# TensorE runs identity matmuls ahead of the first tile's transposes

## The chip, the cores and the metric

One core of one Trainium2 chip runs the whole program. The metric is the device time of one execution in microseconds (us). Three executions of the kernel before took 2296.65, 2305.95 and 2307.74 us; their median, 2305.95 us, is the time before.

## What the reference computes

The input is `x`, 32 sequences of 256 tokens with 128 channels, float32. Four layers follow one another, each added to its input:

```
x = x + attn_a(layernorm(x))     # 16 heads of 8 over all 256 tokens; q, k, v and out each a product of
                                 # a 128x32 basis and 32x128 weights amp*cos(phase)
x = x + ffn(layernorm(x))        # 8 experts, the best 2 of them weighted, 128->256->128, relu, layernorm
x = x + attn_b(layernorm(x))     # 8 heads of 16 in windows of 32 tokens, layernorm, gelu MLP 128->512->128
x = x + ffn(layernorm(x))        # the same experts and weights again
```

## The kernel before, in words

The 8192 tokens are cut into 16 tiles of 512 tokens. The layers are called A, F1, B and F2. A pipeline of ten passes (`PASSES`) runs parts of several tiles at once. Passes 0 to 4 and 6 to 9 are written out, and pass 5 (`LOOP`) is the body of a loop that runs 11 times. Each pass holds three lanes of steps (attention A, attention B, the experts). A planner (`lay_out`) merges them into one fixed order of steps for each engine, from estimated costs. The engines then run their orders and wait on semaphores. Every instruction of an engine goes out in that order, so a step that waits holds back everything behind it on its engine.

The steps that matter here:

- Pass 0 has only the statistics and the normalization of tile 0 for A (`stats`, `norm`, on VectorE with one step on GpSimd). TensorE has no step in it.
- Pass 1 is the first pass of TensorE and has one tile in it, so there is little to overlap. It has three `turn` steps: `("turn", A, 0)`, which transposes the normalized tokens `A_y`; `("turn", A, 1)`, which transposes the output of the attention heads; and `("turn", F1, 0)`, which transposes `F_y`, the input of the experts. Each is four transposes of 128x128 against the identity (line 1223, in `turn_blocks`) into a bank of `one`. ScalarE copies the result (line 884, `A_hi`, `F_hi`), VectorE forms the remainder (line 1089, `A_lo`, `F_lo`), and TensorE multiplies both with weights (line 1217, `split_product`).
- Before a `turn`, TensorE waits for `tok_ready` (the normalized tokens, line 1064) or for `o_normed` (the attention output, line 1133), and for its bank to be free.
- Once only, in pass 1, further waits are hooked in ahead of steps by `every_pass` (the `setup` dictionary): `ident_there` waits for the identity's load (issued at line 738) ahead of `("turn", A, 0)`, and `all_there` for the weights ahead of `("turn", F1, 0)`.
- While TensorE waits at the start, VectorE makes the angles of the A weights (lines 966 to 968, 976 to 983) from the loaded phases, in its own fixed order among the steps of tile 0. ScalarE follows with the sine (line 864) and the weights (lines 866, 868).
- `acc` is the bank in which the experts' outputs are summed (lines 1420 and 1428). Its first use is in pass 2.
- SyncE issues the loads: `x_in` (line 734) once per tile, the identity (line 738), the weights (lines 739 to 751).

The hook that the change extends:

```
if n < 2 and step in setup:
    setup[step]()
if name in do:
    do[name](Place(t, lag(step), slots, before, PASSES[n]), s, *args)
```

Of the kernel before, what the change touches and what calls it, by code (L numbers as in the profile page):

```python
# [17 lines left out]
P = 128  # L18
# [71 lines left out]
A, B, F1, F2 = "A", "B", "F1", "F2"  # L90
# [322 lines left out]
def merged(lanes, ends):  # L413

    at, order = [0] * len(lanes), []
    while any(at[n] < len(lane) for n, lane in enumerate(lanes)):
# [11 lines left out]
          (A, "next F1", F1, "B start", "B end", F2, "F2 end"), (F1, "B start", "B end", F2, "F2 end"),  # L428
          ("B end", F2, "F2 end"), ("F2 end",))
LOOP = 5  # L430


def lanes_of(running):

    a = [*(STREAM[A][CUT[A]:] if A in running else ()), *(STREAM[A][:CUT[A]] if "next A" in running else ())]
    b = [*(STREAM[B][CUT[B]:] if "B end" in running else ()), *(STREAM[B][:CUT[B]] if "B start" in running else ())]
    return a, b, [*ffn_lane(running)]


@functools.cache  # L440
def schedule(n):

    orders, slots, before, state = lay_out(lanes_of(PASSES[n]), schedule(n - 1)[3] if n else None)
    if n == LOOP:
        held = {slot: key for slot, (key, _) in state[3].items()}
        for step, holders in before.items():
            (key, old), = holders
            if old:  # L450
                also = held[user_of(step), slots[step]]
                before[step] = tuple(dict.fromkeys(((key, True), (also, True))))
    return orders, slots, before, state


def lag(step):

    name, s, *args = step
    if s in (A, B):
        return (0 if s == A else 2) - (step in STREAM[s][:CUT[s]])  # L460
    if s == F1:
        early = name in ("turn", "lo", "logits", "route", "gates") or name in ("stats", "norm") and args[0] == 0
        return 0 if early or name in ("hidden", "gate") and args[0] < AHEAD else 1
    return 3 if name == "ffn_out" or name in ("stats", "norm") and args[0] == 1 else 2
# [36 lines left out]
def hybrid_kernel(nc, x, split_raw, wave_phase, wave_amp, direct_w, bias_rows, consts, out):  # L501
# [3 lines left out]
    with ExitStack() as ctx:  # L505
# [3 lines left out]
        def ps(name, shape):  # L509
            return ctx.enter_context(nc.psum_tensor(name, shape, F32))  # L510
# [84 lines left out]
        acc = ps("acc", [P, TILE])  # L595
# [19 lines left out]
        def c_col(name, n=1):  # L615
            at = CONST[name] - (2 * SPAN if CONST[name] > CONST["mask"] else 0)
            return const[:, at:at + n]
# [10 lines left out]
        ident = c_col("ident", P)  # L628
# [59 lines left out]
        def every_pass(eng, engine, do, setup={}):  # L688


            def one_pass(n, t):
                orders, slots, before, _ = schedule(n)
                for step in orders[engine]:
                    name, s, *args = step
                    if n < 2 and step in setup:
                        setup[step]()
                    if name in do:
                        do[name](Place(t, lag(step), slots, before, PASSES[n]), s, *args)

            for n in range(LOOP):  # L700
                if n in setup:
                    setup[n]()
                one_pass(n, n - 1)
            with eng.Fori(LOOP - 1, tiles - 1) as t:
                one_pass(LOOP, t)
            for n in range(LOOP + 1, len(PASSES)):
                one_pass(n, tiles + n - LOOP - 2)

# [500 lines left out]
        def _(pe):  # L1209
            mm = nc.tensor.matmul  # L1210
# [221 lines left out]

            def ident_there():
                pe.wait_ge(ident_loaded.sem, 16)

            def basis_there():
                pe.wait_ge(basis_ready.sem, 1)
# [4 lines left out]
            def all_there():  # L1442
# [5 lines left out]
                            "score": score, "values": values, "o_turn": o_turn, "attn_out": attn_out, "gelu": gelu,  # L1448
                            "gelu_out": gelu_out, "logits": route_logits, "hidden": hidden, "gates": gates_turn,
                            "mix": mix, "expert_out": expert_out},  # L1450
                       {("turn", A, 0): ident_there, ("proj", A, 0): basis_there, ("proj", A, 2): wave_there,
                        ("turn", F1, 0): all_there, 2: all_there})


# [88 lines left out]
```

## Time and profile before

| what | value |
|---|---|
| executions timed | 2296.65, 2305.95, 2307.74 us |
| median | 2305.95 us |
| the profiled execution's own time | 2299.34 us |
| its span, first to last instruction | 2297.5 us |
| mean granted TensorE clock | 0.945 |
| TensorE busy | 2087.4 us, 91% of the span |
| VectorE busy | 1407.4 us, 61% |
| ScalarE busy | 1098.3 us, 48% |
| GpSimd busy | 886.7 us, 39% |

The profiled execution takes 1.84 us more than its span. The granted clock is a share of full speed: 1.00 is 2.4 GHz and 0.50 is 1.2 GHz. Busy time of TensorE is modelled at its ends, so the distance from the start of one matmul to the start of the next is the better price of one. A mark `x4` in a row of the timeline or of the chain means four instructions merged; their start and their time together stand ahead. In brackets stands the idle time before the instruction and what ended it.

### The profile page before, as it was taken

The page shows a single profiled execution, that of the slowest core. Times are in us where ns is not written, and L with a number is a line of the kernel's source. Part 1 is how long each engine was busy: PE and PEld are TensorE (multiplying, and loading weights), DVE is VectorE, ACT ScalarE, POOL GpSimd, SP SyncE. Part 2 cuts the span into 40 slices and gives each one's busy share as a digit, 9 for nine tenths or more (in the row PEclk, how much of TensorE's full clock was granted, in tenths as well). Part 3 has the DMA queues.
Part 4 walks back from the last instruction along what each step waited for, and adds up shares of the span by engine and source line. Part 5 has one row for each costly group of instructions (what it writes and reads, how often), then busy time and mean ns, then how long its engine had stood idle before and what let it go on. Part 6 is the DMA issues. An engine that isn't in the chain of part 4 may idle for free.

```text
span 2297.5 us, 47147 instructions
## 1 busy us (share of the span) xinstructions
PE 2087.4 (91%) x17952; PEld 1697.9 (74%) x17952; DVE 1407.4 (61%) x3551; ACT 1098.3 (48%) x1448; POOL 886.7 (39%) x717
## 2 busy tenths in 40 slices
PE   3598999999899999999999999999989999999876
PEld 2376778787777777777777778777777877877765
DVE  6455766666575665757656675665657566675442
ACT  3353645555364554545445364544536454553332
POOL 2031444443344444334443444443434444434414
PEclk7698999999899999999999999999999999999888
DMA  3010111110110110110111011011101011111101
GB/s 111 5 38 6 38 43 43 43 43 34 34 35 27 43 43 29 43 37 21 43 43 43 29 39 37 24 43 43 36 32 43 27 35 43 43 38 40 41 5 42
DMA packets 57649, 85.04 MB, mean 37 GB/s; under 512 B 6002, under 2 KB 24050, under 8 KB 57204
## 3 DMA queue, kind: packets, MB, share of 16 engines
q1 hardware_dynamic: 57460, 82.14, 11.1%
q8 instruction: 165, 2.70, 0.5%
q14 instruction: 24, 0.20, 0.0%
HBM read 77.40 MB, written 4.72 MB: 36 GB/s over the span
## 4 chain that ended last, share of the span: by engine, by line
PE 70%; DVE 16%; issue 8%; DMA 2%; ACT 2%; POOL 1%; SPq 0%; DVEq 0%; POOLq 0%; ACTq 0%
PE one L1217 17%; PE acc L1428 17%; PE bank L1308 10%; PE one L1223 6%; PE bank L1217 6%; PE one L1347 5%; PE bank L1313 3%; PE one L1386 2%; DMA x_in<-x_dram 2%; DVE B_sum L1064 2%; DVE q_st_A L1101 2%; DVE shift_A L1111 1%; PE bank L1280 1%; PE acc L1420 1%; DVE F_stats L1046 1%
## 5 line engine op out<-in xcount | busy, mean ns | idle before, releaser
L837 POOL TENSOR_TENSOR scratch<-scratch,gate_rows 128x512 f32<-128x512 f32 x512 | 661.4, 1298 | 951.3 <-ACT scratch L943 733.5
L1428 PEld LDWEIGHTS acc<-direct,scratch 128*128 128x128 f32 x4096 | 532.1, 195 | 59.6 <-issue 9.0
L1428 PE MATMUL acc<-direct,scratch 128*128 128x128 f32 x4096 | 567.7, 283 | 5.9 <-POOL scratch L837 5.8
L943 ACT ACTIVATE scratch<-one,direct 128x512 f32<-128x512 f32 x512 | 351.1, 686 | 404.8 <-PE one L1217 403.2
L914 ACT ACTIVATE scratch<-bank 128x1024 f32<-128x1024 f32 (+1 forms) x384 | 348.2, 918 | 269.1 <-PE bank L1313 141.3
L1111 DVE TENSOR_REDUCE shift_A<-bank 128x4 f32<-128x1024 f32 x256 | 310.1, 1222 | 131.0 <-PE bank L1308 130.8
L897 ACT ACTIVATE signed_hi<-bank,const 128x1024 fp32r<-128x1024 f32 (+1 forms) x176 | 184.9, 1069 | 152.6 <-PE bank L1280 85.8
L1217 PE MATMUL one<-F_hi,w_hi 128*128 128x512 f32 x512 | 249.9, 488 | 0.0
L1217 PE MATMUL one<-F_hi,w_lo 128*128 128x512 f32 x512 | 207.9, 406 | 0.0
L1217 PE MATMUL one<-F_lo,w_hi 128*128 128x512 f32 x512 | 207.6, 405 | 0.0
L1111 DVE TENSOR_REDUCE shift_B<-bank 128x4 f32<-128x640 f32 x128 | 102.6, 822 | 98.6 <-PE bank L1313 98.6
L1313 PE MATMUL bank<-mask_bf,pick_bf 64*128 64x160 bf16 x2048 | 149.4, 239 | 0.0
L1308 PE MATMUL bank<-k_st_A,q_st_A 32*128 32x256 f32 x1024 | 124.3, 337 | 11.3 <-DVE shift_A L1111 7.7
L1347 PE MATMUL one<-scratch,values_A 128*32 128x256 f32 x2048 | 133.1, 397 | 0.3 <-ACT scratch L914 0.3
L809 POOL TENSOR_TENSOR F_rstd<-F_var,neg_half 128x4 f32<-128x4 f32 x64 | 65.0, 1015 | 158.3 <-DVE F_var L1056 158.3
L1217 PEld LDWEIGHTS one<-F_hi,w_hi 128*128 128x128 f32 x512 | 102.4, 200 | 29.2 <-issue 9.5
L1308 PEld LDWEIGHTS bank<-k_st_A,q_st_A 32*128 32x128 f32 x1024 | 73.7, 189 | 66.9 <-issue 33.7
L1308 PE MATMUL bank<-q_st_A,k_st_A 32*128 32x256 f32 x1024 | 110.6, 310 | 8.9 <-ACT scratch L914 4.1
L1217 PEld LDWEIGHTS one<-F_lo,w_hi 128*128 128x128 f32 x512 | 99.8, 195 | 24.5
L1217 PEld LDWEIGHTS one<-F_hi,w_lo 128*128 128x128 f32 x512 | 101.2, 198 | 3.4
L1308 PE MATMUL bank<-k_st_B,q_st_B 64*128 64x160 f32 x512 | 78.3, 332 | 27.0 <-DVE k_st_B L1101 25.8
L1308 PEld LDWEIGHTS bank<-q_st_A,k_st_A 32*128 32x128 f32 x1024 | 75.2, 190 | 34.2 <-DVE q_st_A L1117 11.1
(178 smaller groups left out, 3520.0 us busy)
## 6 DMA issues: line engine op xcount, KB each, us to landing
gate_rows<-gates_far_F SPq DMA_DIRECT2D x256, 256.0 KB, 3.3
x_in<-x_dram SPq DMA_DIRECT2D x16, 256.0 KB, 3.0
out<-F_resid SPq DMA_DIRECT2D x16, 256.0 KB, 2.4
gates_far_F<-gates_t SPq DMA_DIRECT2D x128, 4.0 KB
direct<-direct_dram SPq DMA_DIRECT2D x1, 1946.0 KB
scratch<-split_raw_dram SPq DMA_DIRECT2D x1, 1924.0 KB, 10.3
scratch<-wave_phase_dram SPq DMA_DIRECT2D x1, 640.0 KB, 5.3
scratch<-wave_amp_dram SPq DMA_DIRECT2D x1, 640.0 KB, 6.6
```

The costliest lines, as they stand in the source:

```text
L809: nc.gpsimd.tensor_tensor(lane_of[s].rstd[:, :], lane_of[s].var[:, :], neg_half[:, :], ALU.pow).then_inc(sig[s, "rstd_ready"].sem, 1)
L837: nc.gpsimd.tensor_tensor(slot, slot, gate_rows[:, e % GATE_SLOTS, :], ALU.mult).then_inc(sig[s, "hid_gated"].sem, 1)
L897: nc.scalar.activation(signed(t, s, n), proj_bank(t, s, n), ACT.Identity, scale=c_col("s_" + kind), **kw).then_inc(sig[s, "proj_hi"].sem, 1)
L914: nc.scalar.activation(probs_of[s][:, at:at + 2, 0:n], bank[:, t.slots["score", s, q, g], :, 0:n], ACT.Exp, scale=float(DH[s]) ** -0.5).th ...
L943: nc.scalar.activation(hid[:, n % HID_SLOTS, :], one_bank(t, "hidden", s, e, c), ACT.Relu, bias=d_col("b1", at=n)).then_inc(sig[s, "hid_re ...
L1111: v.tensor_reduce(dst[:, at:at + 2, :, 3 * DH[s]], src, AX_X, ALU.max, negate=True).then_inc(sig[s, "max_taken"].sem, 1)
L1217: last = mm(dst, a if tokens is None else b, b if tokens is None else a, start=(i == 0), stop=close and i == 2)
L1223: last = nc.tensor.transpose(dst[:, block_tokens(j)], src(j), ident)
L1308: last = mm(room[:, i, cols], stay[rows, c, block_tokens(2 * seq + blk)], move[rows, c, window(s, seq, blk)], start=True, stop=(s == A))
L1313: last = mm(room[:, i, cols], pick_bf[rows, half, :], mask_bf[rows, half, blk, :], start=False, stop=(half == 1))
L1347: last = mm(ot[VCOL * i:VCOL * (i + 1), window(s, seq, blk)], v_of[s][:, 2 * seq + blk, first:first + VCOL], probs_of[s][:, at, blk * SPAN ...
L1428: last = mm(by_block(acc[:, :])[:, j, :], hid[:, n % HID_SLOTS, block_tokens(j)], d_col("w2", DIM, n * DIM), start=False, stop=(n == FC * ...
```

## The change

Six float32 matmuls of the 128x128 identity with itself, into the first 128 columns of `acc`, are put on TensorE ahead of each `turn` step of pass 1. The hook by step (`ident_there`) issues six as well, behind its wait, so the first `turn` has twelve ahead of it. Nothing reads the results. The order of the steps, the waits and the other engines' instructions stay as they are.

```diff
+KEEP_GOING = {'turn': 6}
...
                     if n < 2 and step in setup:
                         setup[step]()
+                    if n == 1 and name in setup:
+                        setup[name](name)
                     if name in do:
...
             def ident_there():
                 pe.wait_ge(ident_loaded.sem, 16)
+                keep_going("turn")
+
+            def keep_going(name):
+                for _ in range(KEEP_GOING[name]):
+                    mm(acc[:, 0:P], ident, ident, start=True, stop=True)
...
-                       {("turn", A, 0): ident_there, ("proj", A, 0): basis_there, ("proj", A, 2): wave_there,
+                       {**dict.fromkeys(KEEP_GOING, keep_going), ("turn", A, 0): ident_there, ("proj", A, 0): basis_there, ("proj", A, 2): wave_there,
                         ("turn", F1, 0): all_there, 2: all_there})
```

## Rows read from the trace of the kernel before

**Rows 1.** The page: span, and granted clock in 40 slices of 57.4 us.

```profile
span 2297.5 us, 47147 instructions
...
PEclk7698999999899999999999999999999999999888
```

**Rows 2.** The chain that ended last, 0 to 130 us: start, us, what.

```profile
7.14 3.36 DVE gate_rows L966
...
12.25 1.11 DVE A_y L1064 x4
...
18.54 0.61 DVE A_lo L1089
...
19.29 4.19 PE bank L1217 x9
...
91.91 0.30 DVE A_y L1133
...
96.99 1.13 PE one L1367 x4
...
105.98 1.13 DVE F_y L1064 x4
```

**Rows 3.** TensorE's timeline: start, us, line, output<-inputs, count, idle before.

```profile
13.51 1.09 PE L1223 MATMUL one<-const,A_y 128*128 128x128 f32 x4 [13.51 <-DVE A_y L1064]
...
22.84 0.63 PE L1217 MATMUL bank<-A_lo,w_hi 128*128 128x512 f32 x1
...
45.98 1.12 PE L1223 MATMUL one<-const,shift_A 128*128 128x128 f32 x4 [1.47 <-DVE shift_A L1111]
...
90.92 0.65 PE L1223 MATMUL one<-const,ot_sb 128*128 128x128 f32 x4 [0.72 <-ACT ot_sb L922]
92.26 0.66 PE L1223 MATMUL one<-const,A_y 128*128 128x128 f32 x4 [0.68 <-DVE A_y L1133]
...
119.14 1.06 PE L1420 MATMUL acc<-direct,gates_t 128*128 128x128 f32 x8
119.95 0.48 PE L1217 MATMUL one<-F_hi,w_hi 128*128 128x512 f32 x1
...
198.69 0.66 PE L1367 MATMUL one<-wave,reson 128*128 128x128 f32 x4 [0.57 <-DVE reson L1101]
...
586.96 1.91 PE L1428 MATMUL acc<-direct,scratch 128*128 128x128 f32 x8
588.52 0.77 PE L1217 MATMUL one<-F_hi,w_hi 128*128 128x512 f32 x1
```

**Rows 4.** Stretches: length; PE, PEld, DVE, ACT, POOL busy (count); granted clock; DMA share; GB/s.

```profile
24.00:27.40 3.40, 0.00 (x0) 0.00 (x0) 2.06 (x3) 2.75 (x3) 0.00 (x0) 0.92 0.00 0
27.40:31.00 3.60, 0.00 (x0) 0.00 (x0) 2.17 (x2) 2.67 (x2) 0.00 (x0) 0.50 0.00 0
40.00:61.00 21.00, 13.92 (x94) 8.50 (x96) 11.32 (x11) 5.94 (x6) 1.43 (x1) 0.50 0.00 1
85.00:92.00 7.00, 4.65 (x56) 2.32 (x52) 2.90 (x8) 4.68 (x6) 0.00 (x0) 1.00 0.00 1
97.00:107.00 10.00, 1.11 (x4) 0.92 (x4) 5.83 (x29) 0.00 (x0) 2.05 (x2) 0.50 0.09 26
107.00:116.00 9.00, 4.27 (x18) 3.81 (x19) 3.41 (x26) 0.80 (x2) 1.27 (x1) 0.50 0.00 0
```

**Rows 5.** SyncE's timeline: the issue of the identity's load.

```profile
1.33 0.49 SPq L738 DMA_DIRECT2D const<-consts_dram  x1
```

**Rows 6.** DMA issues: the same load, KB, us from issue to landing.

```profile
const<-consts_dram SPq DMA_DIRECT2D x1, 64.0 KB, 2.7
```

**Rows 7.** SyncE's timeline: loads of a tile, first two and last of eleven in the loop.

```profile
575.92 0.41 SPq L734 DMA_DIRECT2D x_in<-x_dram  x1
713.70 0.40 SPq L734 DMA_DIRECT2D x_in<-x_dram  x1
...
1934.90 0.39 SPq L734 DMA_DIRECT2D x_in<-x_dram  x1
```

## The prediction

> **What bounds the kernel now.** I read the page first, for the share of the span that the change can touch at all. The granted clock of the forty slices is between 6 and 8 tenths in the first five and 9 in most that follow [rows 1]. So the start, some 120 us, is where TensorE runs slowly, and the loop behind it is not. The hook asks for pass 1 alone, which is this start, so no instruction of the loop is new.
>
> Second, the chain that ended last, for the start. VectorE leads it there: it makes the angles of the A weights from 7.14 us, then the normalized tokens `A_y` from 12.25 us, then more angles, and only at 18.54 us `A_lo` [rows 2]. TensorE comes in at 19.29 us, with nine matmuls of 4.19 us in all. The four transposes at 13.51 us are not on the chain at all. Later VectorE leads again: `A_y` of the attention at 91.91 us, `F_y` at 105.98 us.
>
> Third, TensorE's timeline with the granted clock beside it. The record gives a clock of 0.92 for 24.0 to 27.4 us, in which TensorE does nothing, and 0.50 right after [rows 4]. Before 24 us the record also says 1.00, but the durations do not bear that out: the four transposes at 13.51 us take 1.09 us, like the 1.12 us of four at 45.98 us, where the clock is 0.50 (1.2 GHz), and not like the 0.65 us of four at 90.92 us, where it is 1.00 (2.4 GHz) [rows 3, 4]. I take it that TensorE starts at the lower level and is raised after the nine matmuls, when it has nothing to do, and loses the level again before its next work.
>
> **The change part by part.** There are 24 new matmuls in the whole program: twelve ahead of the first `turn` (six from the hook by step, six from the hook by name), six ahead of `("turn", A, 1)`, six ahead of `("turn", F1, 0)`. A float32 matmul shows as two instructions: eight rows for the four matmuls of the line 1420. At the higher level eight instructions take from 119.14 to 119.95 us, 0.101 us each; at the lower, from 586.96 to 588.52 us, 0.195 us each (the matmul behind them takes 0.77 us there and 0.48 us at the higher level) [rows 3]. So six matmuls are twelve instructions: 1.2 us or 2.3 us.
>
> - **The twelve ahead of the first `turn`: 0.** The identity is asked for at 1.33 us and lands 2.7 us later, at 4.0 us [rows 5, 6]. Twenty-four instructions at the lower level are 4.7 us, so they end by 8.7 us. `A_y` is not there before 13.36 us (12.25 + 1.11) [rows 2]. The work that hides them is VectorE's angles; without that cover they would cost up to 4.7 us. Nothing else is queued behind them on TensorE. If the level were raised by them, the transposes at 13.51 us would take 0.65 us in place of 1.09 us, but `A_lo` begins at 18.54 us because VectorE is late, so that buys nothing either.
> - **The level at 19.29 us: 0, from a range of 0 to -2.1 us.** The nine matmuls on the chain take 4.19 us at the lower level and half of it at the higher. From the end of the identity matmuls (8.7 us or sooner) to `A_y` TensorE idles 4.8 us, and from 14.6 to 19.29 us another 4.7 us with four transposes between. In the trace it had lost the level at 27.4 us, after idling since 23.47 us (22.84 + 0.63), which is 3.9 us [rows 3, 4]. Both idle times are longer than this one, so I take 0 and keep -2.1 us for the range. The Trainium skill, page "TensorE: Matmul & The Clock Gate", section "Why this matters for your kernels", advises warming TensorE up with matmuls ahead of those that are to run fast, and in the same table says that an idle gap between bursts takes it back to the lower clock. By the first half of that rule this part would be -2.1 us; by the second, which speaks against the change here and with which the row at 27.4 us agrees, it is 0.
> - **The six ahead of `("turn", A, 1)`: +0.4 us, from +0.4 to +1.5 us.** Here the change puts work on the chain. TensorE issues them right behind the transposes at 90.92 us, and the transposes at 92.26 us stand behind them. The eight matmuls at 119.14 us show 1.06 us but make room for the next after 0.81 us, so the last 0.25 us of a group overlaps with what follows [rows 3]. With that overlap the six begin at 91.32 us (90.92 + 0.40) and end at 92.5 us at the higher level, without it they go from 91.57 to 92.8 us; the start at 92.26 us is then 0.3 or 0.5 us late, and I take 0.4 us. At the lower level the transposes before take 1.12 us, so `A_y` comes at 92.7 us instead of 92.2 us, and the six end at 94.2 us (90.92 + 0.9 + 2.3): 1.5 us late. The stretch from 85 to 92 us has a clock of 1.00 [rows 4], so I keep the 0.4 us. ScalarE, VectorE and TensorE all follow one another there, so the delay reaches the end of the pass in full. If the six keep the level up a little longer, the four matmuls of line 1367 at 96.99 us would take 0.66 us, as at 198.69 us, and not 1.13 us [rows 2, 3]; that would give the 0.4 us back. I don't count on it.
> - **The six ahead of `("turn", F1, 0)`: 0.** They follow the matmuls of line 1367, which end at 98.1 us, and take 2.3 us at the lower level, to 100.4 us. `F_y` is ready at 107.1 us (105.98 + 1.13) [rows 2], so they are hidden by the load, the statistics and the normalization; without this cover they would cost 2.3 us. Whether they hold the level until 107 us: TensorE would idle 6.7 us first, so no; if it did, the 4.27 us of TensorE from 107 to 116 us could halve, -2.1 us [rows 4].
>
> Sum: 0 + 0 + 0.4 + 0 = +0.4 us on the profiled execution's own 2299.34 us (span 2297.5 us and 1.84 us around it). That execution lies 6.6 us under the median of the runs shown. I therefore place the sum on the middle of the four executions known, (2299.34 + 2305.95) / 2 = 2302.6 us, which gives 2303.0 us. About 0.5% of the time, 11.5 us, is what a measurement of this kernel can tell from no change; the sum is far below, and so are all its bounds together (-2.1 - 2.1 - 0.5 + 0.4 = -4.3 to +1.5 us).
>
> **The rivals.**
> 1. *The level survives to the projection.* The nine matmuls at 19.29 us run at 2.4 GHz and the chain moves by up to 2.1 us: 2302.6 - 2.1 + 0.4 = 2300.9 us. For it: the transposes between the two idle times are work too. Against: the loss of the level after 3.9 us of idling [rows 4]. The skill's page, Part 4, "PE-mode transpose", says that a transpose does not count as busy as a matmul does. By that sentence the transposes could not hold the level; the rows here do not separate the two.
> 2. *The six ahead of `("turn", A, 1)` meet the lower level.* 2302.6 + 1.5 = 2304.1 us. For it: the clock is 0.50 from 40 to 61 us and again from 97 us, so it changes its level in between, and 90.92 us need not fall in a fast stretch in every execution. Against: 1.00 from 85 to 92 us [rows 4].
> 3. *The loop settles at a longer tile (slower).* In the loop a tile takes (1934.90 - 575.92) / 10 = 135.9 us on average, but the first interval takes 137.78 us [rows 7]. A start that is moved could leave the loop's slow stretches in worse places for all ten intervals: 10 x 1.9 = +19 us, 2321.6 us. It decides the outcome from 1.15 us per tile (11.5 / 10). For it: the executions of the same kernel already differ by 11 us. Against: they do so without any change, and a shift of 0.4 us is small against that. The same could go the other way, to 2283.6 us.
> 4. *The change doesn't do what it says.* The identity matmuls never raise the level at all. Then the time is that of the forecast, 2303.0 us, and only the durations tell.
>
> **How the numbers follow.** Chances: forecast 0.67, rival 1 0.13, rival 2 0.12, rival 3 0.05 (half to either side), rival 4 0.03. The likeliest is 2303.0 us. The range takes the executions' own spread, 2296.65 to 2307.74 us, widened by the bounds that are not remote, -2.1 and +1.5 us: 2295 to 2309 us. Left out are rival 3 and a median that falls beyond the spread, under 2 in 10. Faster by over 0.5% (under 2294.4 us): 0.025 from rival 3 and as much for rival 1 with executions near the low end of the spread, 0.05. Slower by over 0.5% (above 2317.5 us): 0.025 from rival 3 and a little for rival 2, 0.03. Within: 0.92.
>
> **What would show it.** Right: 24 instructions into `acc` from about 4 us, done before 10 us; transposes near 13.5 us followed by `A_lo` at 18.5 us as before; nine matmuls from 19.3 us at 0.43 us from start to start; the transposes of `("turn", A, 1)` some 0.4 us later behind `A_y`; twelve instructions between 98 and 101 us, then `F_y` as before. Rival 1 would show in nine matmuls within about 2.1 us and the sine on ScalarE that much sooner; rival 2 in the second `turn` more than 1 us behind `A_y`; rival 3 in the spacing of the tile loads; rival 4 in identity matmuls that stay at 0.2 us each and a first clock record that is unchanged. The prediction is wrong if the start up to the third `turn` moves by more than 3 us, or the time by more than 11.5 us.

## The result, and the profile after

The changed kernel is a little faster: 2292.01 us (median of 18 executions, 2282.85 to 2304.72) against 2305.21 us of the kernel before (18 executions beside them, 2296.01 to 2308.82). The ratio is 0.9949, 95% interval 0.9936 to 0.9961. The forecast was no change, 2303.0 us in a range from 2295 to 2309 us.

The page of the changed kernel, span and granted clock in 40 slices:

```profile
span 2284.3 us, 47242 instructions
...
PEclk6798999999999999999999999999999999999988
```

The span is 13.2 us shorter, and 95 instructions more were recorded [rows 1]. Line numbers are three higher in the changed kernel (1226 for 1223, 1220 for 1217, 1370 for 1367), and line 1445 is that of the new matmuls. TensorE's timeline of the start:

```profile
3.87 4.29 PE L1445 MATMUL acc<-const 128*128 128x128 f32 x24 [3.87 <-DMA const<-consts_dram]
11.39 1.11 PE L1226 MATMUL one<-const,A_y 128*128 128x128 f32 x4 [3.22 <-DVE A_y L1067]
17.25 0.77 PE L1220 MATMUL bank<-A_hi,w_hi 128*128 128x512 f32 x1 [4.75 <-DVE A_lo L1092]
...
88.72 0.66 PE L1226 MATMUL one<-const,ot_sb 128*128 128x128 f32 x4 [0.72 <-ACT ot_sb L925]
89.22 1.50 PE L1445 MATMUL acc<-const 128*128 128x128 f32 x12
90.56 0.60 PE L1226 MATMUL one<-const,A_y 128*128 128x128 f32 x4
...
95.16 0.85 PE L1370 MATMUL one<-wave,reson 128*128 128x128 f32 x4 [1.56 <-DVE reson L1104]
95.81 2.87 PE L1445 MATMUL acc<-const 128*128 128x128 f32 x12
105.15 1.11 PE L1226 MATMUL one<-const,F_y 128*128 128x128 f32 x4 [6.48 <-DVE F_y L1067]
```

The twelve matmuls ahead of the first `turn` run from 3.87 to 8.16 us and wait for nobody. Two stretches of the same kernel show what they do to the clock (columns as in [rows 4]):

```profile
8.20:11.00 2.80, 0.00 (x0) 0.00 (x0) 2.73 (x6) 0.02 (x1) 2.80 (x3) 0.85 1.00 420
11.00:17.00 6.00, 1.11 (x4) 0.71 (x4) 5.90 (x7) 0.60 (x1) 0.94 (x3) 0.50 1.03 442
```

The upper level is lost again before 11 us, while TensorE idles; the four transposes at 11.39 us take 1.11 us, the lower level's time. So in this kernel the twelve matmuls warm nothing that follows. The start is 2.1 us earlier than before, from `A_y` on, because the phases landed sooner and one VectorE instruction of the angles took 0.83 us and not 3.35 us. That was chance: in a second profile of the same kernel (`e6_change_again`) it took 3.25 us again, and `A_lo` began at 18.44 us, as before.

The rest lies in the loop, none of whose instructions the change touches. What ended TensorE's waits, the kernel before (us in total, times, longest):

```profile
PE one L1223 <- issue: 25.0, 10, 2.8
PE one L1217 <- issue: 16.2, 10, 2.3
```

And the changed kernel, where the second of these waits is not there at all:

```profile
PE one L1226 <- issue: 26.4, 10, 3.3
```

"Issue" means that TensorE waited for nothing that the profile shows: no semaphore, no other engine. Ten times is once for each jump from the end of the loop to its head (eleven turns, ten jumps). TensorE's timeline at the first jump, before:

```profile
623.34 0.65 PE L1223 MATMUL one<-const,A_y 128*128 128x128 f32 x4 [2.69 <-issue]
623.75 0.31 PE L1217 MATMUL one<-w_hi,B_hi 128*128 128x128 f32 x1
623.89 0.27 PE L1217 MATMUL one<-w_lo,B_hi 128*128 128x128 f32 x1
624.00 0.27 PE L1217 MATMUL one<-w_hi,B_lo 128*128 128x128 f32 x1
624.11 0.32 PE L1217 MATMUL one<-w_hi,B_hi 128*128 128x128 f32 x1
624.23 0.42 PE L1217 MATMUL one<-w_lo,B_hi 128*128 128x128 f32 x1
624.44 0.42 PE L1217 MATMUL one<-w_hi,B_lo 128*128 128x128 f32 x1
624.66 0.41 PE L1217 MATMUL one<-w_hi,B_hi 128*128 128x128 f32 x1
626.71 0.47 PE L1217 MATMUL one<-w_lo,B_hi 128*128 128x128 f32 x1 [1.64 <-issue]
```

And after:

```profile
620.12 0.65 PE L1226 MATMUL one<-const,A_y 128*128 128x128 f32 x4 [2.53 <-issue]
...
621.31 0.42 PE L1220 MATMUL one<-w_hi,B_hi 128*128 128x128 f32 x1
621.52 0.41 PE L1220 MATMUL one<-w_lo,B_hi 128*128 128x128 f32 x1
```

Both stand still at the head of the loop (2.69 and 2.53 us). Before, TensorE then gets through four transposes and seven matmuls and stands still again, although the next matmul is one of twelve of the same kind. After, the twelve run through.

The profile also counts the packets of the instruction queue (`q8`), by which code comes to the engines. In the kernel before there is none from 619.00 to 620.60 us, but one from 620.60 to 623.34 us (the first wait) and one from 623.34 to 626.71 us (up to the end of the second). The rows give packets, MB and share of the 16 DMA engines:

```profile
q8 instruction: 1, 0.02, 2.2%
```

```profile
q8 instruction: 1, 0.02, 1.6%
```

In the trace such a packet lands between 1.3 and 1.9 us before the end of each of the twenty waits. That is what a TensorE shows that stands still until its code has come, though the rows do not say for which engine a packet is. In the changed kernel the packet of the jump comes between 617.40 and 620.12 us, and the next one only between 621.75 and 622.90 us, without a wait of TensorE.

The loads of a tile show what the second wait is worth. SyncE's timeline, first and last load in the loop, after:

```profile
572.51 0.41 SPq L737 DMA_DIRECT2D x_in<-x_dram  x1
...
1922.38 0.39 SPq L737 DMA_DIRECT2D x_in<-x_dram  x1
```

That is 1349.87 us for ten tiles, 135.0 us each, against 1358.98 us, 135.9 us each [rows 7]: 9.1 us of the 13.2 us. The start and what is ahead of the first loop turn's load make 3.4 us (575.92 - 572.51), and the end 0.7 us. The 3.4 us are not a gain of the change: 2.1 us of them are the chance of the start, and in the second profile the same load goes out at 578.80 us, later than before.

### The profile page after: what moved, and what is told of

Same layout as the page of the kernel before. It is cut to its first block, busy times and chain, and to the rows that moved or that the text cites. A ratio compares the mean times of both kernels' runs of the same rounds, so it can differ in the third digit from the quotient of the medians.

```text
span 2284.3 us, 47242 instructions
## 1 busy us (share of the span) xinstructions
PE 2093.2 (92%) x18000; PEld 1706.9 (75%) x18000; DVE 1406.3 (62%) x3551; ACT 1098.1 (48%) x1448; POOL 889.0 (39%) x717
## 3 DMA queue, kind: packets, MB, share of 16 engines
q8 instruction: 164, 2.69, 0.5%
## 4 chain that ended last, share of the span: by engine, by line
PE 71%; DVE 16%; issue 7%; DMA 2%; ACT 2%; POOL 1%; DVEq 0%; SPq 0%; POOLq 0%; ACTq 0%
PE acc L1431 17%; PE one L1220 17%; PE bank L1311 10%; PE one L1226 7%; PE bank L1220 6%; PE one L1350 5%; PE bank L1316 3%; PE one L1389 2%; DMA x_in<-x_dram 2%; DVE B_sum L1067 2%; DVE q_st_A L1104 2%; DVE shift_A L1114 1%; PE bank L1283 1%; PE acc L1423 1%; DVE F_stats L1049 1%
```

## The experiments

**Theory 1:** the change works by the number of its instructions. They move the loop's code in TensorE's instruction stream, and where the loop's head stands in a packet of instructions (a block that the instruction queue brings in one piece) decides whether TensorE waits for code a second time after the jump. **Theory 2:** the matmuls work as matmuls, through TensorE's clock or through what they shift at the start. Each kernel was timed beside the kernel before on the same chip.

**Spare instructions in place of the matmuls** (`e1_filler96`):

```diff
+            def idle_instructions(n):
+                for _ in range(n):
+                    pe.sem_inc(spare.sem, 1)
...
                 pe.wait_ge(ident_loaded.sem, 16)
+                idle_instructions(48)
...
+            def f1_there():
+                idle_instructions(48)
+                all_there()
```

> The kernel before, without identity matmuls, with 96 increments of a spare semaphore on TensorE in pass 1 (48 ahead of the first turn, 48 ahead of the third), which are about as many instructions as the 24 matmuls bring (48 loads of weights, 48 matmuls). Theory 1 (the place of the loop's code in TensorE's instruction stream): the second issue wait of each loop turn, on a 128x128 matmul of split_product, is gone (0 of 10, from 16.2 us in all), and the time is 10 to 16 us under the kernel before, ratio 0.993 to 0.996, like the changed kernel. Theory 2 (the matmuls themselves, by TensorE's clock or by what they shift at the start): nothing of it remains, ratio 0.999 to 1.001, ten waits as before.

Measured: 2283.23 us against 2302.01 us, ratio 0.9909 (0.989 to 0.9929), which is more than the changed kernel had gained. All of TensorE's waits for issue:

```profile
PE one L1224 <- issue: 26.9, 10, 3.5
```

The second wait is gone without a single matmul. Theory 2 is not needed for the gain. The gain itself was larger than the 10 to 16 us expected; the second run of the change, below, shows that the waits alone do not give its size.

**The matmuls with 160 spare instructions besides** (`e2_mm_filler160`): the changed kernel, with 100 of them in `ident_there` and 60 in `f1_there`.

```diff
                 pe.wait_ge(ident_loaded.sem, 16)
+                idle_instructions(100)
                 keep_going("turn")
...
+                idle_instructions(60)
```

> The changed kernel with all its 24 matmuls and 160 increments of a spare semaphore besides (100 ahead of the first turn, 60 ahead of the third), so that TensorE's code is moved by about 256 instructions in all, which is one packet of instructions if a packet holds 256. Theory 1: the loop's code stands in its packet as in the kernel before, the second issue wait is back (10 of about 1.6 us each) and the gain is gone, ratio 0.999 to 1.001. Theory 2: the matmuls are all there, ratio 0.993 to 0.996 as in the changed kernel.

Measured: 2307.58 us, ratio 1.0019 (1.0007 to 1.0031). The waits for issue:

```profile
PE acc L1451 <- issue: 27.4, 2, 19.2
PE one L1227 <- issue: 23.9, 10, 2.8
PE one L1221 <- issue: 18.7, 10, 2.5
```

All 24 matmuls are there, and the gain is not. The second wait is back, ten times. The ratio is above 1 because the spare instructions were dearer than I had meant, which TensorE's timeline shows:

```profile
19.17 5.35 PE L1451 MATMUL acc<-const 128*128 128x128 f32 x24 [19.17 <-issue]
24.36 0.60 PE L1227 MATMUL one<-const,A_y 128*128 128x128 f32 x4
26.46 0.47 PE L1221 MATMUL bank<-A_hi,w_hi 128*128 128x512 f32 x1 [1.50 <-DVE A_lo L1093]
...
28.40 0.40 PE L1221 MATMUL bank<-A_lo,w_hi 128*128 128x512 f32 x1
```

A hundred of them from 4.0 to 19.17 us are 0.15 us each, so they held up the start by some 5 us: the second turn's transposes go out at 96.25 us and not at 90.92 us. The same rows show the idea of the change at work, where no long wait of TensorE lies between. The transposes follow the identity matmuls at once and take 0.60 us, and the nine matmuls of line 1221, 1.50 us behind them, start 0.24 us apart ((28.40 - 26.46) / 8) and not 0.44 us as in the kernel before ((22.84 - 19.29) / 8) [rows 3]. They came too late to gain anything.

The loop is free of that, and SyncE's timeline gives it as (1938.89 - 579.83) / 10 = 135.9 us a tile, the kernel before to the tenth:

```profile
579.83 0.41 SPq L738 DMA_DIRECT2D x_in<-x_dram  x1
...
1938.89 0.39 SPq L738 DMA_DIRECT2D x_in<-x_dram  x1
```

**Only the twelve ahead of the first turn** (`e3_first12`):

```diff
-                    if n == 1 and name in setup:
+                    if n == 1 and name in setup and step == ("turn", A, 0):
```

> The changed kernel with only the twelve matmuls ahead of the first turn (48 instructions), none ahead of the second and third. Theory 1: 48 instructions move the loop's head away from the packet's end too, no second issue wait, and the time is that of the changed kernel or up to 0.5 us less since the six ahead of the second turn are gone: ratio 0.993 to 0.996; the second turn starts 1.34 us behind the transposes before it, as in the kernel before, and not 1.84 us. Theory 2, if what counts is the work ahead of the second and third turn: 0.999 to 1.001.

Measured: 2281.91 us, ratio 0.9912 (0.9888 to 0.9937). TensorE's timeline at the second turn:

```profile
91.69 0.66 PE L1226 MATMUL one<-const,ot_sb 128*128 128x128 f32 x4 [0.72 <-ACT ot_sb L925]
93.03 0.66 PE L1226 MATMUL one<-const,A_y 128*128 128x128 f32 x4 [0.68 <-DVE A_y L1136]
```

The second turn begins 1.34 us behind the transposes before it, and 1.84 us in the changed kernel: the six there cost 0.5 us. There was no second wait in the loop: TensorE's only waits for issue are ten at its head, 25.6 us in all. Half of the instructions gain at least as much as all of them, and more than the 0.993 to 0.996 expected.

**The loop written out** (`e5_unrolled`), from the kernel before:

```diff
-            with eng.Fori(LOOP - 1, tiles - 1) as t:
+            for t in range(LOOP - 1, tiles - 1):
                 one_pass(LOOP, t)
```

> The kernel before with the loop of eleven tiles written out, so that no engine jumps back. Theory 1 (the loop's jump makes TensorE wait for code, 25.0 us at the head of the loop and 16.2 us behind it): both kinds of issue waits are gone and the time falls by 25 to 41 us, ratio 0.982 to 0.989. Theory 2 says nothing of the jump: ratio 0.998 to 1.002, unless the longer code costs something.

Measured: 2240.95 us, ratio 0.9731 (0.9709 to 0.9752), more than theory 1 had foreseen. TensorE has no wait for issue left. SyncE's timeline:

```profile
576.82 0.38 SPq L734 DMA_DIRECT2D x_in<-x_dram  x1
...
1874.52 0.38 SPq L734 DMA_DIRECT2D x_in<-x_dram  x1
```

A tile takes 129.8 us in place of 135.9 us: 61.3 us less in ten tiles, while the two waits came to 25.0 + 16.2 = 41.2 us. The same stretch of both kernels (columns as in [rows 4]), before:

```profile
580.00:1870.00 1290.00, 1216.86 (x10641) 998.89 (x10640) 819.87 (x2100) 638.94 (x852) 521.62 (x419) 0.96 0.11 36
```

and written out:

```profile
580.00:1870.00 1290.00, 1254.11 (x11177) 1023.29 (x11177) 859.21 (x2208) 675.68 (x896) 541.53 (x438) 0.99 0.12 38
```

The granted clock is 0.99, not 0.96. At the jump TensorE not only stands still but also loses its level: in the timeline of the kernel before at the first jump, matmuls up to 624.11 us are 0.11 to 0.14 us apart, and from 624.23 us on 0.21 us, and the granted clock from 624.10 to 631.20 us is 0.52. It falls like that at each of the ten jumps. An estimate from the two mean clocks: 0.96 means that 8% of the 1290 us were at the lower level, 0.99 that 2% were, some 77 us less. A TensorE that works throughout gets half as much done in that time, so it can lose up to 39 us. That is enough for the other 20 us, but it is argued, not shown alone; the written-out loop also spares the other engines' jumps and the computing of semaphore values.

**The change once more** (`e6_change_again`), because the spare instructions had gained more than the matmuls:

> The changed kernel itself, on the same chip and beside the same runs of the kernel before as the three kernels that follow; the first comparison gave 0.9949, while 96 spare instructions without any matmul gave 0.9909. Theory 1 (place of the loop's code) with nothing else: the same as with the spare instructions, 0.989 to 0.993. Rival: the matmuls ahead of the second and third turn give something back, 0.9936 to 0.9961 again.

Measured: 2284.6 us against 2302.15 us, ratio 0.9936 (0.991 to 0.9962). The interval reaches into both expectations. It does not say whether the matmuls give something back, beyond the 0.5 us of the second turn; that stays open. The profile of this run shows that the sizes scatter for another reason too. TensorE's waits for issue in it are the ten at the head (25.7 us), as in the first profile of the change (26.4 us), but a tile takes (1913.44 - 578.80) / 10 = 133.5 us and not 135.0 us. The loop's stretch in the first and in the second profile:

```profile
580.00:1870.00 1290.00, 1230.07 (x10730) 1011.73 (x10731) 825.48 (x2100) 644.29 (x858) 523.17 (x421) 0.97 0.12 36
580.00:1870.00 1290.00, 1230.12 (x10855) 1010.88 (x10855) 837.82 (x2130) 651.48 (x868) 527.76 (x425) 0.98 0.12 37
```

The shorter tile goes with the higher granted clock, 0.98 against 0.97, and with the same waits. So one profile can show that a wait is gone, but not what that is worth to a few microseconds.

**Sixteen matmuls in place of six** (`e7_sixteen`):

```diff
-KEEP_GOING = {'turn': 6}
+KEEP_GOING = {'turn': 16}
```

> The changed kernel with sixteen matmuls ahead of each turn (64 in all, 256 instructions) instead of six. Theory 1: the code is moved by one whole packet of instructions, so the second issue wait is back (10 waits, 14 to 20 us in all) and the loop takes 135 to 137 us a tile again; ahead of the second turn the matmuls cost some 2 us more: ratio 1.000 to 1.002. Theory 2 (the matmuls keep TensorE going): at least the gain of six, ratio 0.997 or less.

Measured: 2299.55 us, ratio 0.9989 (0.9972 to 1.0005). The waits for issue:

```profile
PE one L1226 <- issue: 24.7, 10, 2.8
PE one L1220 <- issue: 15.8, 10, 2.6
```

and TensorE's timeline at the second turn:

```profile
90.63 0.66 PE L1226 MATMUL one<-const,ot_sb 128*128 128x128 f32 x4 [0.72 <-ACT ot_sb L925]
91.12 3.74 PE L1445 MATMUL acc<-const 128*128 128x128 f32 x32
94.70 0.60 PE L1226 MATMUL one<-const,A_y 128*128 128x128 f32 x4
```

More of the same takes the gain away: 256 instructions bring the second wait back, ten times, ahead of the same matmul as in the kernel before. The second turn is 2.7 us later than in the kernel before (94.70 - 90.63 = 4.07 us, against 1.34 us). The time came out a little lower than expected, but not below 1 beyond its interval.

**The change and the loop written out** (`e8_unrolled_mm24`), both edits together:

> The changed kernel with its loop written out, to be read against the kernel before with its loop written out (0.9731, 0.9709 to 0.9752). Theory 1: where no engine jumps, the place of the code is worth nothing and neither are the matmuls, ratio 0.970 to 0.976, within 5 us of the kernel written out without them. Theory 2: the gain of 12 us comes on top, ratio 0.966 to 0.969.

Measured: 2242.19 us, ratio 0.9738 (0.9716 to 0.976), beside 0.9731 (0.9709 to 0.9752) without the matmuls. Where nothing jumps, the change is worth nothing.

**Sixteen spare instructions** (`e9_filler16`): as `e1_filler96`, with 8 and 8 in place of 48 and 48.

> The kernel before with 16 spare instructions on TensorE in pass 1 (8 ahead of the first turn, 8 ahead of the third). Theory 1: at the loop's head some 30 instructions run in the kernel before until the second wait; now it is some 15, so the second wait comes sooner and lasts longer, 2.2 to 3.2 us each and 22 to 32 us in all (16.2 us before), on an earlier matmul, and the time is 3 to 10 us above the kernel before, ratio 1.001 to 1.005. Theory 2: no matmuls, ratio 0.999 to 1.001.

Measured: 2311.06 us, ratio 1.0038 (1.0023 to 1.0053), slower than the kernel before. The waits for issue:

```profile
PE one L1224 <- issue: 28.1, 10, 3.5
PE one L1218 <- issue: 24.8, 10, 3.3
```

and the first jump on TensorE's timeline:

```profile
622.21 1.11 PE L1224 MATMUL one<-const,A_y 128*128 128x128 f32 x4 [3.38 <-issue]
625.79 0.45 PE L1218 MATMUL one<-w_hi,B_hi 128*128 128x128 f32 x1 [2.47 <-issue]
```

The second wait now stands behind the four transposes and ahead of all the matmuls, seven matmuls sooner, and is 2.5 us long instead of 1.6 us. Sixteen instructions that do nothing move it by as many places as theory 1 says: seven matmuls, their loads of weights and a few others.

## Why the prediction was wrong, point by point

- **The step that failed** is the first one: "So the start, some 120 us, is where TensorE runs slowly, and the loop behind it is not. The hook asks for pass 1 alone, which is this start, so no instruction of the loop is new." No instruction of the loop is new, but all of them stand 95 places further on, by the count of recorded instructions. The sum has no term for that. It should have had one: 16.2 us of waits for issue on line 1217, ten of 1.62 us, which could go, and as the experiment with sixteen spare instructions shows could also have grown to 24.8 us. In the profile they went (-16.2 us), and the wait at the loop's head grew by 1.4 us. Nor was the loop free of slow stretches: from 580 to 1870 us its granted clock is 0.96, with a fall at each jump. The first five digits of the clock's row are 7, 6, 9, 8 and 9 [rows 1], not all between 6 and 8 as the prediction read them, so only the first two slices and the fourth stand out.
- **The twelve ahead of the first turn: 0.** Held. They took 4.29 us for the 4.7 us of the working, 3.2 us before `A_y`. The start's 2.1 us were chance, and that they equal the bound of rival 1 is chance too.
- **The level at 19.29 us: 0.** Held, as the clock row above shows: raised by the matmuls, lost again ahead of the transposes. The nine matmuls began at the lower level (17.25 us). Rival 1 did not come. The 3.9 us of idling that the working counts with were too long: the level in the kernel before fell by 27.0 us, not at 27.4 us (the clock from 26.5 to 27.0 us is 0.88), and in the changed kernel by 10.2 us (0.86 from 10.0 to 10.2 us), some 2 us after the last of the twelve. That speaks for the 0 all the more.
- **The six ahead of the second turn: +0.4 us.** Measured +0.5 us (1.84 - 1.34 us), inside its bounds, and in this profile partly given back where line 1370 took 0.85 us and not 1.12 us; in the second profile it took 1.12 us. Rival 2 did not come in either profile.
- **The six ahead of the third turn: 0.** Held: done at 98.7 us, 6.5 us before `F_y`. They took 2.87 us for the 2.3 us of the working, which cost nothing there.
- **Rival 3** looked in the right place, the length of a tile in the loop, but put it down to where the clock's slow stretches fall, and gave the faster side, 2283.6 us, a chance of 0.025. What decides whether the second wait comes is the code after the jump. The clock's slow stretches then add to the size, as the two profiles of the change show (135.0 and 133.5 us a tile).
- **Rival 4** did not come: the 24 instructions of the twelve took 4.29 us, less than the 4.7 us of the lower level, and the level is seen to fall after them.
- **The chances.** 0.92 for no change rested on every term that I had priced being small. They were; the one that mattered was not among them.

The traces show the mechanism first: a wait that no semaphore explains, only behind the loop's jump and close behind a packet of code, that 16 instructions move, 96 remove and 256 restore. The instruction queue of the kernel before has this row on its page, 16.4 KB for a packet:

```profile
q8 instruction: 165, 2.70, 0.5%
```

The Trainium skill, page "Runtime: NRT & Kernel Launch", section "Instruction fetch mechanics", says that code comes in blocks of 256 instructions, fetched in sequence, and that a taken branch to code that is not at hand stalls until its block has been fetched. The runs agree with the 256: 48 or 96 instructions ahead of the loop take the second wait away, 256 bring it back at the same matmul. They do not tell 256 from 128, which would fit these counts too; no run moved the loop by 128, and none put spare instructions behind the loop. The same section says that the cost of crossing a block's boundary is mostly hidden. Close behind a jump it is not: 1.6 us each time with eleven matmul instructions in between (four transposes and seven matmuls), 2.5 us with the four transposes alone. The changed kernel fetched 164 packets in place of 165, so it was not spared the fetching, only most of the standing still for it.

## What to carry to other kernels

An edit ahead of a hardware loop also moves the loop's code, and a gain or loss of some tenths of a per cent can come from that alone; a control with as many idle instructions, or the loop written out, tells it from the edit's own effect. Look through the waits for "issue" that come once per turn of the loop, and count the other instructions ahead of the loop as part of its tuning. Here the waits were worth more than the idea: the loop written out gained 2.7%, and the identity matmuls then nothing.

## What the runs showed of the hardware that was not expected

- A jump back to the loop's head cost TensorE 2.5 us on average (25.0 us in ten), and 1.6 us again (16.2 us in ten) where the loop's code stood as in the kernel before, 2.5 us again (24.8 us in ten) with it 16 instructions further on, and nothing more with it 48 or 96 further on.
- At each of the twenty waits of the kernel before, the instruction queue had brought a packet, and TensorE went on 1.3 to 1.9 us after it had landed.
- A semaphore increment on TensorE takes 0.15 us from one to the next, more than a float32 128x128 matmul instruction at the upper level (0.101 us).
- The granted clock reads 1.00 from the start of the span until it first falls (by 27.0 us in the kernel before), while the transposes at 13.51 us of the kernel before ran at the lower level's speed [rows 3].
